# A graph layer and a top-2 mixture of experts on one core: routing inside the graph products, results added into stored rows

## The diff under test

Routing moves into the graph layer. As soon as one or two strips are finished (`ROUTES`), VectorE chooses their two experts, TensorE counts how many earlier rows chose each expert, and each (row, expert) pair has a place in the region of that expert. An indirect transfer writes a note of two numbers (row number, gate weight) at that place in a DRAM table `notes`; one transfer carries 128 notes. At the end the table is read back and six small products turn it into the slots' tables. The strips come in another order. Eight of 21 steps of weight splitting (`BETWEEN`) are done between products, on ScalarE and GpSimd; the other 13 follow on ScalarE, their low parts on VectorE (`AFTER`). Each finished strip is also stored to a DRAM array `sums`. The expert stage weighs each result on ScalarE and adds it into `sums` by an indirect transfer with an addition; `combine` goes, and `deliver` copies `sums` to the output with two transfers.

The diff, cut to its core (the removed `route` and `combine` are shown above):

```diff
+MATRICES = [(0, 0, "both"), (0, 1, "both"), (0, 2, "both"), (1, 7, "low"), (1, 6, "low"), (1, 5, "low"), (1, 4, "low"),
+            (1, 1, "low"), (1, 1, "high"), (1, 4, "high"), (1, 5, "high"), (1, 0, "both"), (0, 3, "both"),
+            (1, 6, "high"), (1, 7, "high"), (0, 4, "both"), (0, 5, "both"), (0, 6, "both"), (0, 7, "both"),
+            (1, 3, "both"), (1, 2, "both")]
...
+BETWEEN = [(42, 43, 45), (42, 44, 46), (45, 47, 48), (48, 50, 51), (51, 53, 54), (54, 56, 57), (57, 59, 60), (60, 62, 63)]
...
+LEAVES = (42, 45, 48, 50, 53, 56, 60)
+ROUTES = [(7, 6), (5, 4), (1, 0), (3,), (2,)]
+BY_POOL = (0, 1, 2, 3, 4, 5, 6, 7)
+AFTER = (11, 12, 15, 16, 17, 18, 19, 20)
...
+            for route in self.routes[:-2]:
+                if route.last is unit:
+                    at = min(d + 6, end - 1)
+                    for kind, n in (("choose", at), ("weigh", at + 1), ("order", min(at + 2, end))):
+                        inside[n].append((kind, route))
+                    after[min(at, end - 1)].append(("rank", route))
+                    for k in range(route.count // SUB):
+                        notes_at[at + 2 + 2 * k].append(("note", (route, k)))
+        for n, steps_of in enumerate(BETWEEN):
+            for kind, at in zip(("fetch", "high", "low"), steps_of, strict=True):
+                (notes_at if kind == "fetch" else inside)[at].append((kind, n))
...
+        def store_x2(unit):
+            pool.wait_ge(x2_ready, unit.u + 1)
+            if unit.u >= 2:
+                pool.wait_ge(x2_stored[unit.u % 2], 16 * (unit.u // 2))
+            pool.dma_start(of_unit(sums, unit), acc[:, unit.tile:unit.tile + unit.count, :]
+                           ).then_inc(x2_stored[unit.u % 2], 16)
...
+        def send_notes(route, part):
+
+            pool.wait_ge(place_ready, route.u + 1)
+            pool.wait_ge(note_ready, route.u + 1)
+            for n in range(part * SUB, (part + 1) * SUB):
+                for k in range(2):
+                    to = place[:, route.u % NOTES, k, n:n + 1].bitcast(U32)
+                    pool.indirect_dma_start(notes, bass.IndirectOffsetOnAxis(ap=to, axis=0),
+                                            note[:, route.u % NOTES, k, n, :], None).then_inc(notes_sent[route.u % NOTES], 16)
...
+        def choose(unit):
...
+            dve.wait_ge(logits_made, unit.logits)
+            step(dve.tensor_tensor(lg[:, 0:n, :], ps_gate[:, unit.tile:unit.tile + n, :],
+                                   gb[:, :, :].broadcast_to([P, n, E]), ALU.add))
+            for k in range(n):
+                last = dve.max(best[:, k, :], lg[:, k, :])
+            step(last)
+            for k in range(n):
+                last = dve.max_index(best_at[:, k, :], best[:, k, :], lg[:, k, :])
+            step(last)
...
+            dve.tensor_tensor(mask[:, out, 0:n, :], hot[:, 0, 0:n, :], hot[:, 1, 0:n, :], ALU.add
+                              ).then_inc(mask_ready, 1)
+            if unit.u:
+                dve.wait_ge(exp_ready, unit.u)
+            dve.tensor_tensor(col[:, 0, 0:n], best[:, 0:n, 1], best[:, 0:n, 0], ALU.subtract).then_inc(diff_ready, 1)
...
+        def order(unit):
...
+            dve.wait_ge(rank_made, unit.u + 1)
+            step(dve.tensor_tensor(lg[:, 0:n, :], ps_rank[:, tiles, :], region[:, 0:1, :].broadcast_to([P, n, E]), ALU.add))
+            step(dve.tensor_tensor(region[:, 0, :], region[:, 0, :], ps_new, ALU.add))
...
+            step(dve.tensor_tensor(cand[:, :, 0:n, :], hot[:, :, 0:n, :],
+                                   lg[:, 0:n, :].unsqueeze(1).broadcast_to([P, 2, n, E]), ALU.mult))
+            step(dve.tensor_reduce(spot[:, :, 0:n], cand[:, :, 0:n, :], AX.X, ALU.add))
+            if unit.u >= NOTES:
+                dve.wait_ge(notes_sent[out], sent_by(unit.u))
...
+        def tables():
+
+            lane = consts[:, at_const["row"]]
+            dve.wait_ge(slots_made, 1)
+            dve.tensor_scalar(ids[:, :], ps_slots[:, 0, :], float(N), float(N - 1), ALU.add, ALU.min)
+            step(dve.tensor_scalar(owner[:, 0, :], ps_slots[:, 0, :], 0.0, lane, ALU.is_equal, ALU.mult))
+            dve.scalar_tensor_tensor(dst[:, :], ps_slots[:, 0, :], float(N), owner[:, 0, :], ALU.add, ALU.add)
+            dve.tensor_copy(gates[:, :], ps_slots[:, 1, :])
+            dve.tensor_copy(tile_expert[0:1, :], ps_slots[0:1, 2, :])
...
+        dve.wait_ge(x2_ready, left.u + 1)
+        moments(left.tile, left.count)
+        choose(routes[-2])
+        x2(right)
+        dve.wait_ge(x2_ready, right.u + 1)
+        moments(right.tile, right.count)
+        roots_of_last()
+        order(routes[-2])
+        choose(routes[-1])
+        order(routes[-1])
+        slots()
+        for n in AFTER:
+            low_part(n)
+        tables()
 
...
+        def ranks(unit):
...
+                pe.wait_ge(place_ready, unit.u)
+            pe.matmul(out, before_b[:, :], seen[:, 0:n, :], start=True, stop=False, skip_group_check=True)
+            for k in range(n - 1):
+                pe.matmul(out[:, k + 1:n, :], ones_b[:, :], seen[:, k:k + 1, :].broadcast_to([P, n - 1 - k, E]),
+                          start=False, stop=(k == n - 2), skip_group_check=True)
+            for k in range(n):
+                last = pe.matmul(ps_new, ones_b[:, :], seen[:, k, :], start=(k == 0), stop=(k == n - 1),
+                                 skip_group_check=True)
+            last.then_inc(rank_made, 1)
 
...
-        def scatter(q):
-            pool.wait_ge(o_ready, q + 1)
+        def add(q):
+
+            pool.wait_ge(yo_ready, q + 1)
             if q >= 1:
-                pool.wait_ge(yo_stored[1 - q % 2], 16 * ((q + 1) // 2))
-            pool.indirect_dma_start(parts,
-                                    bass.IndirectOffsetOnAxis(ap=dst[:, q:q + 1].bitcast(U32), axis=0),
-                                    yo[:, q % 2, :], None).then_inc(yo_stored[q % 2], 16)
-
+                pool.wait_ge(added[1 - q % 2], 16 * ((q + 1) // 2))
+            pool.indirect_dma_start(sums, bass.IndirectOffsetOnAxis(ap=dst[:, q:q + 1].bitcast(U32), axis=0),
+                                    yo[:, q % 2, :], None, compute_op=ALU.add).then_inc(added[q % 2], 16)
...
+            if not is_int(q) or q >= 1:
+                act.wait_ge(o_ready, q)
+                if not is_int(q) or q >= 3:
+                    act.wait_ge(added[1 - k], q * 8 - (8 if k else 16))
+                act.activation(yo[:, 1 - k, :], plain[:, 1 - k, :], ACT.Copy, scale=gate[:, 1 - k:2 - k]
+                               ).then_inc(yo_ready, 1)
 
...
+def deliver(nc, ctx, sums, out):
...
+    def part(ap, k):
+        return ap[k * N // PARTS:(k + 1) * N // PARTS, :]
...
+        sp.dma_start(part(out, 0), part(sums, 0)).then_inc(out_stored, 16)
+        sp.wait_ge(out_stored, 16 * PARTS)
...
     def _(act):
...
+        act.dma_start(part(out, 1), part(sums, 1)).then_inc(out_stored, 16)
```

More of the change, by code:

```diff
@@ L195, in scripted @@
             inside[d - 1].append(("z", t))
[L196 to L200, removed]
+        notes_at = {n: [] for n in range(end + 8)}
+        for unit, e in zip(self.units, LEAVES):
+            d = e + (unit in self.units[:-4])
+            for kind, n in (("exp", e), ("relu", e), ("x2", e + 1), ("row", e + 2), ("norm", d + 3), ("turned", d + 5)):
                 inside[min(n, end)].append((kind, unit))
-            for kind, n in (("turn", e + 4), ("logit", e + 6)):
+            for kind, n in (("turn", d + 3), ("logit", d + 4)):
                 after[min(n, end)].append((kind, unit))
+            for route in self.routes[:-2]:
[9 more added lines that the diff above has]
+                (notes_at if kind == "fetch" else inside)[at].append((kind, n))
         first = list(self.pieces[0])
@@ L231, in scripted @@
                 out += after[n]
-        return out + late
+        out += late
+        for n in range(end + 1, end + 8):
+            out += notes_at[n]
+        return out
     def numbered(self):
-        n_run = n_sum = n_columns = 0
+        n_run = n_sum = n_columns = n_choose = n_logit = 0
         self.sums_by = [0] * NB
@@ L253, in numbered @@
                 self.columns_by[what] = n_columns
+        for route in self.routes[-2:]:
+            route.logits = n_logit if route is self.routes[-2] else NT // YT
+        for unit in self.units[-2:]:
+            unit.chosen = len(self.routes) - 1
         holders = [None] * (RING + SPARE)
@@ L265, in numbered, with graph_layer @@
         self.runs_by = [sum(len(p.runs) for ps_ in self.pieces[:t + 1] for p in ps_) for t in range(NB)]
[L266 to L271, removed]
+        late = sorted(range(RING), key=lambda s: -free_at[holders[s]])
+        place = {old: new for new, old in enumerate(late)}
+        for kind, what in self.script:
+            if kind in ("piece", "load") and what.slot < RING:
+                what.slot = place[what.slot]
+        self.holders = [holders[k] for k in late] + holders[RING:]
```

(176 more changed lines are left out.)

543 lines of the change are left out of this document (235 added, 308 removed), and 8 rows, old and new, of the table ORDER.

## The computation

```python
def gnn(x, adj, w):                      # x 4096 x 256, adj 4096 x 4096, w 256 x 256
    A = adj + eye(4096)
    d = rsqrt(sum(A, axis=1))
    return elu(((A * d[:, None] * d[None, :]) @ x) @ w)

def ffn(x, gate_w, gate_b, w1, b1, w2, b2):   # 8 experts, each 256 -> 512 -> 256
    logits = x @ gate_w + gate_b
    vals, idx = top_k(logits, 2)
    weights = one_hot(idx, 8) weighted by softmax(vals)
    h = relu(einsum('bsh,ehf->bsef', x, w1) + b1)
    return einsum('bseh,bse->bsh', einsum('bsef,efh->bseh', h, w2) + b2, weights)

x = x + gnn(layernorm(x), adj, w)
x = x + ffn(layernorm(x), ...)           # all float32
```

## Where the time went without the edit

| | |
|---|---|
| time, median of 3 runs (lowest to highest) | 890.48 us (890.34 to 890.58) |
| time of the profiled execution | 890.47 us |
| span of the profiled execution | 888.7 us |
| TensorE busy | 726.1 us (82%) |
| VectorE busy | 563.2 us (63%) |
| ScalarE busy | 381.8 us (43%) |
| GpSimd busy | 195.5 us (22%) |
| mean DMA rate | 184 GB/s |

### Its profile

One profiled execution on the slowest core, in us unless ns is written; L12 is line 12 of the kernel. 1 busy time (PEld: TensorE's weight loads), 2 busy tenths in 40 slices (PEclk: granted clock), 3 DMA queues, 4 the chain that ended last, 5 costly groups with the idle time before them and its releaser, 6 DMA issues. The chain is left out here.

```text
span 888.7 us, 15563 instructions
## 1 busy us (share of the span) xinstructions
PE 726.1 (82%) x5424; PEld 684.7 (77%) x5425; DVE 563.2 (63%) x961; ACT 381.8 (43%) x513; POOL 195.5 (22%) x185
## 2 busy tenths in 40 slices
PE   5878989999999999999995112489999999999800
PEld 5878989999999999999995101378888888888700
DVE  3665775777768655885666299555555555555446
ACT  4757565445555545655654233122222222222223
POOL 0000000000000000110000657145555555455300
PEclk9989889999999999999997555599999999999955
DMA  9969877765865775666541141412222222222179
GB/s 339 408 272 370 338 281 292 280 238 195 323 231 204 287 267 176 223 221 237 194 135 47 61 141 48 165 61 66 77 67 71 66 75 71 65 71 71 54 245 327
DMA packets 49476, 163.56 MB, mean 184 GB/s; under 512 B 5840, under 2 KB 26576, under 8 KB 36880
## 3 DMA queue, kind: packets, MB, share of 16 engines
q1 hardware_dynamic: 35920, 131.64, 40.6%
q0 software_dynamic: 9152, 27.01, 9.3%
q10 hardware_dynamic: 4352, 4.20, 1.4%
HBM read 145.13 MB, written 17.69 MB: 183 GB/s over the span
## 5 line engine op out<-in xcount | busy, mean ns | idle before, releaser
L760 PE MATMUL ps_prod<-w1r,w2l 128*128 128x256 f32 x1664 | 309.2, 287 | 11.6 <-DVE w2l L614 7.9
L760 PEld LDWEIGHTS ps_prod<-w1r,w2l 128*128 128x128 f32 x1664 | 264.9, 195 | 12.5 <-DVE w2l L614 8.7
L760 PE MATMUL ps_prod<-w1l,w2l 128*128 128x256 f32 x832 | 237.8, 286 | 0.0
L760 PEld LDWEIGHTS ps_prod<-w1l,w2l 128*128 128x128 f32 x832 | 162.1, 195 | 0.0
L614 DVE TENSOR_TENSOR w2l<-raw,w2l 128x2048 fp32r<-128x2048 f32 x49 | 112.3, 2291 | 76.1 <-ACT w2l L477 76.1
L477 ACT ACTIVATE w2l<-raw 128x2048 fp32r<-128x2048 f32 x49 | 93.7, 1912 | 99.7 <-PE ps_prod L760 84.8
L1204 POOL DMA_INDIRECT parts<-yo,dst x71 | 70.1, 987 | 116.7 <-DVE yo L1261 116.4
L435 POOL DMA_DIRECT2D xe<-x_in x9 | 6.9, 767 | 395.2 <-DVE w1l L639 319.1
L1231 ACT ACTIVATE hr<-ps_ht 128x512 fp32r<-128x512 f32 x71 | 42.4, 597 | 117.6 <-PE ps_ht L1318 117.6
L1310 PE MATMUL ps_o<-w2r,hr 128*128 x284 | 85.7, 302 | 4.1 <-issue 2.5
L1310 PE MATMUL ps_o<-w2l,hr 128*128 x284 | 80.3, 283 | 0.0
(11 more groups left out here) (171 smaller groups left out, 1301.8 us busy)
## 6 DMA issues: line engine op xcount, KB each, us to landing
raw<-adj_in SPq DMA_DIRECT2D x49, 1024.0 KB, 5.9
raw<-adj_rows_in SPq DMA_DIRECT2D x25, 1024.0 KB, 6.9
spare_r<-adj_in SPq DMA_DIRECT2D x8, 1024.0 KB, 5.0
y<-parts SPq DMA_DIRECT2D x32, 256.0 KB, 8.9
spare_l<-adj_in SPq DMA_DIRECT2D x7, 1024.0 KB, 4.8
spare_l<-adj_rows_in SPq DMA_DIRECT2D x6, 1024.0 KB, 9.0
b1a<-w_in SPq DMA_DIRECT2D x10, 512.0 KB, 4.3
acc<-x_in SPq DMA_DIRECT2D x8, 512.0 KB, 12.1
```

The lines of the kernel that those rows point to most:

```text
L760: last = pe.matmul(halves[b.group.half][:, i, :], lhs, rhs, start=(b.first and sub == 0 and i % 2 == 0 and q == 0), stop=(b.closes and sub ...
```

## A guess before measuring

TensorE was taken to set the time in the graph products and expert stage, nearly idle between. 890 less 43 (gap) and 26 (end), plus 9 (4 routing, 5 adding scatters), gives 830 us, range 806 to 866.

## Timing with the edit

New time over old: 1.0416, so slower.

The changed kernel takes 928.73 us (median of 4 runs, 923.97 to 929.33) against 890.53 us before: a ratio of 1.0416, with a 95% interval of 1.038 to 1.0451. The profiled execution took 929.19 us, its span is 927.4 us. Slower by 38 us, where a gain of 60 was forecast.

A forecast was written before the change was run, and what follows sets the result against it.

The forecast's parts named there:

- The allowance for the scatters: Expert stage: an adding scatter, like a plain one landing in 2.4 us, fits the 3.7 us slot; 5 us allowed.
- the right rival: Expert stage: an adding scatter over 4.7 us; at 5.2 us for 71 slots adds 105 us, about 930; slower: chance 0.09.
- The gap between graph and experts: Last graph product to first transpose of gathered rows: 95.7 us shrinks to about 53, 43 saved.
- 4 lost in the products: Graph products: routing work that VectorE and TensorE take in order adds 4 us.
- its own 10 us for notes: After the last product: the last strip's eight note scatters, about 1 us each to issue and 2.4 to land.
- The end: After TensorE's last work: 46 us replaced by a 4 MB copy within DRAM, 13 us, perhaps 20 in all; saves 26.

## Review

### Why the prediction was wrong

**The main cause.** The changed kernel is 38 us slower because its expert stage goes at the pace of adding scatters that follow each other one at a time. Each takes 3.8 us to land, against 2.4 us for the plain scatter of before, and some 0.75 us pass until the next is issued: 4.55 us, and 4.64 on average over 70 slots ((903.3 - 578.2) / 70), where a slot took 3.78 before. The stage takes 333.1 us instead of 273.7: 59.4 us lost. With the addition taken out of the scatter and all waits kept, the kernel took 890.91 us, the time of before. With two arrays, so that two adding scatters may run at once, it took 912.90 us (4.33 us a slot): a second limit lies just below the first, the next gather that stands behind a late scatter and its longer issue (1.58 us for 0.98). With the gathers issued ahead of the scatters as well it took 860.46 us, the stage 267.6 us, though each scatter still took 1.58 us to issue and 3.8 us to land. So what costs is the waiting in series and, behind it, the gather waiting its turn, not the work of the additions.

**The allowance for the scatters: this step failed.** The forecast set the plain landing of 2.4 us against a slot of 3.7 us, found 1.3 us to spare and allowed 5 us in all. It was mis-sized three times. The landing grew by 1.4 us, just past the margin. The margin left out the time from a landing to the next issue (0.75 us: landed at about 704.7, issued at 705.40), so by these numbers some 0.55 us were to spare (3.7 - 2.4 - 0.75). And the weighing on ScalarE was priced at nothing, although the gathers stand behind the scatters in GpSimd's order: with the plain scatter in place and the weighing kept, the stage still took 292.7 us, 19 more than before. In the changed kernel the series hides this third error. The forecast named the right rival, an adding scatter that must read before it writes and sets the pace, and gave it too small a chance; its condition, a scatter of over 4.7 us, was not met by the landing (3.8 us) but nearly by the whole step from issue to issue (4.55 us). That the rival's time, about 930 us, lies so near the measured 928.73 is luck: it took 105 us lost in the experts and nothing elsewhere, where the experts lost 59.4 us and the start of the experts and the end fell 44 us short. Swapping the order of gather and scatter alone left the kernel at 927.38 us, because the series holds the pace anyway.

The Trainium skill, "DMA: Bandwidth & Descriptors", section "Rules for kernel authors", says that an accumulating transfer reads its destination and writes it later and that nothing holds the bytes between, so that the one before has to be waited for. The landing of 3.8 us beside 2.4 fits the first part, though no row shows the reading itself. In the run with two arrays two adding scatters overlapped without landing later; what may overlap without losing an addition no run here shows.

**The gap between graph and experts: right for all but the notes.** The forecast let the experts start 39 us earlier (43 saved between the parts, 4 lost in the products). They started 2.7 us earlier. With the 64 note transfers and the waits on them left out, in one run, the first gathered rows were transposed at 517.24 us instead of 569.31 before: 52 us earlier, near what the forecast gives without its own 10 us for notes. The rest of the sum was sound; the notes took back 49.4 us. The step that failed is their price: the forecast counted only the last eight, at a microsecond each to issue and 2.4 us to land like a scatter of whole rows. The transfers that touch the table of notes took 10.1 us in the median to land (2.3 to 13.3), GpSimd spent 74.9 us issuing 64 of them while ScalarE waited for its row norms and weight transfers (36 us between 400 and 500 us), and loads that had nothing to do with them slowed down: a block of the adjacency matrix landed in 10.6 us with notes about and in 5.7 us without, in the same stretch. ScalarE and GpSimd each take their work in order, so late transfers became stops of TensorE, the longest 16.1 us. Putting one weight transfer ahead of the notes only moved ScalarE's wait and gave 932.60 us. How GpSimd's order and the slower loads share the cost stays open. The same chain runs after the last product: ScalarE stood at a weight matrix before it could work out the last route's gate weights, as its timeline and GpSimd's show:

```profile
534.12 1.06 ACT L804 ACTIVATE w1r<-ring_end 128x1024 fp32r<-128x1024 f32 x1 [17.24 <-DMA ring_end<-w_in]
...
538.17 0.19 ACT L791 ACTIVATE col<-col 128x4 f32<-128x4 f32 x1
...
539.73 0.96 POOL L646 DMA_INDIRECT notes<-note,place  x1 [10.24 <-DVE note L1050]
```

The Trainium skill, "DMA: Bandwidth & Descriptors", section "Specifications", gives 512 bytes as the least transfer for full rate. A note has 8 bytes; the runs show the slowdown beside it, not its mechanism.

**The end: right in kind, smaller.** The forecast took 26 us off the end (20 us for 46); 18.0 came off (27.7 us for 45.7). The copy of 4 MB within DRAM took 15.6 us (911.8 to 927.4), where the rate of the old stretch gave 13. Most of the miss lies ahead of it: the last adding scatter waits for the one before and is issued at 903.27 us, 3.6 us after the last product's end, lands 3.8 us later, and the copy starts only at 911.8, 4.7 us behind that. What fills these 4.7 us the profile does not show.

**The sum.** Against the forecast of 830 us, the experts cost 54 more than allowed (59 for 5), the start of the experts came 36 later (2.7 won for 39) and the end gave 8 less: 98 us, which is what lies between 830 and 928.7.

### What to carry to other kernels

When a transfer's completion releases the next of its kind, compare the pace of the loop with the whole step from issue to issue (issue, landing, and the time until the waiting engine issues again), and price an adding transfer as slower than a plain one; alternate between two destinations if the step is longer than the loop, and price the sum of the two, which no run here includes. On an engine that takes its work in order, keep what the critical engine waits for (the next gather) ahead of what nobody waits for (the result's scatter), but expect the full gain only once both limits are gone: here two arrays alone gave about 16 us, the new order alone nothing clear of the spread, both together about 68. Many transfers of a few bytes are not free because they move few bytes: look at what the loads beside them do.

### What the runs showed of the hardware that was not expected

An indirect scatter of 128 rows of 1 KB takes 0.98 us to issue on GpSimd and 2.4 us to land; with an addition in DRAM 1.58 and 3.8 us, the same when two to separate arrays overlap. The adding scatter also moves in smaller packets: between 640 and 840 us the changed kernel has 5504 packets between 512 B and 2 KB, 128 for each of 43 adding scatters, and the run with the plain scatter has none; the transfer engines were busy 35.6% of that time at 57 GB/s, against 21.2% at 66 GB/s. That the longer landing comes from the packets is not shown. With transfers of 128 notes of 8 bytes under way, loads of 1 MB went from 5.7 to 10.6 us, and a weight matrix of 512 KB issued between 510 and 540 us landed after 24.0 us, against 3.7 us for one issued between 500 and 530 us in the run without notes (other loads ran beside both, so this is no clean pair). Between 520 and 530 us of the changed kernel the transfer engines were fully occupied at 160 GB/s, and only 3.4% of that on the queue of the notes; between 490 and 500 us of the run without notes about the same share moved 375 GB/s. The two rows (length, busy us of PE, PEld, DVE, ACT, POOL, then clock, DMA share, GB/s):

```profile
520.00:530.00 10.00, 0.00 (x0) 0.00 (x0) 0.76 (x5) 0.00 (x0) 7.36 (x8) 0.50 1.00 160
```

```profile
490.00:500.00 10.00, 4.50 (x27) 3.94 (x26) 4.06 (x28) 4.49 (x6) 0.27 (x1) 0.50 1.03 375
```
